# One form for all expert tiles in a mixture-of-experts decoder layer: rows stationary, weights moving 256 wide, one transpose back

### What does this kernel compute?

```python
topk_idx, topk_w = _route(tokens, router_weight, router_bias)     # tokens: 2048 x 256, 4 of 32 experts each
gate_vals = jax.nn.silu(jnp.einsum('th,eih->tei', tokens, gate_w))  # gate_w, up_w: 32 x 128 x 256
up_vals = jnp.einsum('th,eih->tei', tokens, up_w)
hidden_vals = gate_vals * up_vals
expert_out = jnp.einsum('tei,ehi->teh', hidden_vals, down_w)        # down_w: 32 x 256 x 128
sel = jnp.take_along_axis(expert_out, topk_idx[:, :, None], axis=1)
mixed = (sel * topk_w[:, :, None].astype(sel.dtype)).sum(1)
...
x = _layernorm(x + mixed + shared)
```

### Which lines change?

The gathered rows become the stationary operand of the gate and up products, and the gate and up weights of one expert move together, 256 columns wide: six matmuls for each tile in place of twelve. The weights' buffers are laid out anew for it (gate and up of one half of the depth in one buffer). The hidden values then have rows on the partitions, so a float32 transpose on TensorE, into the free half of the bank that the rows' transposes use, brings them back, and the split into high part and rest reads that bank. The routing weight is multiplied in together with gate and up; the eviction of the down product is a plain copy. A gathered buffer is released after the hidden values are formed, not after the down product. The lags from the split on grow by two steps (and the whole loop with them), and NT falls from 96 to 95.

```diff
-NT = NB * TOPK + NE
+NT = NE + NB * TOPK - 1
...
-        c.we_hi, c.we_lo = ([sb(f"{name}{j}", [P, 1 + j // 4, NE * EI], F16) for j in range(5)] for name in ("we_hi", "we_lo"))
+        c.we_hi, c.we_lo = ([sb(f"{name}{j}", [P, 2, NE * EI], F16) for j in range(KT + 1)] for name in ("we_hi", "we_lo"))
...
-    IX = 16
+    IX = 20
...
-    L_GT, L_GU, L_SILU, L_HI, L_DN, L_YO = 2, 4, 6, 7, 9, 10
+    L_GT, L_GU, L_SILU, L_TR = 2, 4, 6, 8
+    L_HI, L_DN, L_YO = 9, 11, 12
...
+    TR_BANK = [b[:, D:D + P] for b in banks[5:8]]
... SyncE
-            wait(sp, yo_r, n - G + 1)
+            if by_table(n - G):
+                sp.wait_ge(eh_r, n - G + 1)
+                sp.wait_ge(ix_r, n - G + 1)
             sp.dma_start(xg[:, n % G], c.x_rows[bass.ds(rows[n % REGS] if n >= NE else rows[n], P), :]).then_inc(gathered[n % G], 16)
... ScalarE
                 wait(act, gu_ps, n - U + 1)
+                if by_table(n - L_TR):
+                    act.wait_ge(ehlo_r, n - L_TR + 1)
                 act.activation(gT[:, n % U], GT_BANK[n % len(GT_BANK)], ACT.Copy).then_inc(gt_r, 1)
             n = i - L_HI
             if live(n, NT):
-                act.wait_ge(eh_r, n + 1)
                 wait(act, dn_ps, n - U + 1)
-                act.activation(eh_hi[:, n % U], eh[:, n % U], ACT.Copy).then_inc(ehhi_r, 1)
+                act.wait_ge(tr_ps, n + 1)
+                act.wait_ge(gt_ps, min(n + L_TR + 1, NT))
+                act.activation(eh_hi[:, n % U], TR_BANK[(n + L_TR) % len(TR_BANK)], ACT.Copy).then_inc(ehhi_r, 1)
... VectorE
-                dve.tensor_scalar(yo[:, n % YO], DN_BANK[n % 2][:, 0:D], xg_word(F32, n % G, 1), None, ALU.mult).then_inc(yo_r, 1)
+                dve.tensor_copy(yo[:, n % YO], DN_BANK[n % 2][:, 0:D]).then_inc(yo_r, 1)
...
-                dve.tensor_tensor(eh_lo[:, n % U], eh[:, n % U], eh_hi[:, n % U], ALU.subtract).then_inc(ehlo_r, 1)
+                dve.tensor_tensor(eh_lo[:, n % U], TR_BANK[(n + L_TR) % len(TR_BANK)], eh_hi[:, n % U], ALU.subtract).then_inc(ehlo_r, 1)
...
-                wait(dve, ehlo_r, n - U + 1)
-                dve.tensor_tensor(eh[:, n % U], GU_BANK[n % len(GU_BANK)][:, EI:2 * EI], eg[:, n % U], ALU.mult).then_inc(eh_r, 1)
+                wait(dve, tr_ps, n - U + 1)
+                dve.wait_ge(gathered[n % G], 16 * (n // G + 1))
+                dve.scalar_tensor_tensor(eh[:, n % U], GU_BANK[n % len(GU_BANK)][:, EI:2 * EI], xg_word(F32, n % G, 1), eg[:, n % U],
+                                         ALU.mult, ALU.mult).then_inc(eh_r, 1)
... TensorE
-                products(GU_BANK[n % len(GU_BANK)], lambda s_, k, m: E[s_][m * KT + k][:, 0, bass.ds(e, EI)], lambda s_, k, m: gT[:, n % U, s_, k], 2, P).then_inc(gu_ps, 1)
+                t = 0
+                for x_, y_ in ((0, 0), (1, 0), (0, 1)):
+                    for k in range(KT):
+                        done = pe.matmul(GU_BANK[n % len(GU_BANK)][:, 0:2 * EI].rearrange("p (m w) -> p m w", m=2), gT[:, n % U, x_, k],
+                                         E[y_][k][:, :, bass.ds(e, EI)], start=t == 0, stop=t == 5)
+                        t += 1
+                done.then_inc(gu_ps, 1)
+            wait(pe, gt_r, min(i - len(GT_BANK) + 1, NT))
+            if by_table(i - len(TR_BANK) - L_TR):
+                pe.wait_ge(ehlo_r, i - len(TR_BANK) - L_TR + 1)
+            n = i - L_TR
+            if by_table(n):
+                pe.wait_ge(eh_r, n + 1)
+                pe.transpose(TR_BANK[i % len(TR_BANK)], eh[:, n % U], ident[:]).then_inc(tr_ps, 1)
             n = i
             if live(n, NT):
                 pe.wait_ge(gathered[n % G], 16 * (n // G + 1))
-                wait(pe, gt_r, n - len(GT_BANK) + 1)
```

More of the change, by code:

```diff
@@ L1112, in pair @@
         def pair(parts, piece, n):
-            return parts[piece][:, :, 2 * n * EI:(2 * n + 2) * EI]
+            m, k = (slice(piece // KT, piece // KT + 1), piece % KT) if piece < 2 * KT else (slice(0, 2), KT)
+            return parts[k][:, m, 2 * n * EI:(2 * n + 2) * EI]
         def arrived(piece):
@@ L1830, in expert_layer, with by_table @@
     ix_r = sem("ix_r")
+    tr_ps = sem("tr_ps")
+    def by_table(n):
+        return live(n, NT)
     def on_sync(sp, dead):
@@ L1846, in on_sync @@
                     skip_runtime_bounds_check_because="the table's rows are at most NE * CAP")
-            wait(sp, yo_r, n - G + 1)
+            if by_table(n - G):
+                sp.wait_ge(eh_r, n - G + 1)
+                sp.wait_ge(ix_r, n - G + 1)
             sp.dma_start(xg[:, n % G], c.x_rows[bass.ds(rows[n % REGS] if n >= NE else rows[n], P), :]).then_inc(gathered[n % G], 16)
         for q in range(YO):
-            sp.wait_ge(stored[q], 16 * NT // YO)
+            sp.wait_ge(stored[q], 16 * len(range(q, NT, YO)))
         for n in range(NB):
@@ L1992, in on_tensor @@
     def on_tensor(pe):
[L1993 to L2002, removed]
         owners = [e * EI for e in range(NE)]
@@ L2041, in tile @@
                     pe.wait_ge(tab_ready, 2)
-                for t, (x_, y_) in enumerate(((0, 0), (0, 1), (1, 0))):
-                    done = pe.matmul(DN_BANK[n % 2][:, 0:D].rearrange("p (h w) -> p h w", h=2), H[x_][:, n % U], E[y_][4][:, :, bass.ds(e, EI)],
+                for t, (x_, y_) in enumerate(((0, 0), (1, 0), (0, 1))):
+                    done = pe.matmul(DN_BANK[n % 2][:, 0:D].rearrange("p (h w) -> p h w", h=2), H[x_][:, n % U], E[y_][KT][:, :, bass.ds(e, EI)],
                                      start=t == 0, stop=t == 2)
```

### What does the profiler show before the change?

The page is one execution under the profiler, slowest core; times in us unless marked ns, Lnnn a source line. Parts: engine busy times, 40 slices in busy tenths (PEclk is TensorE's granted clock), DMA queues, the critical chain, the costliest instruction groups (busy, mean ns, idle before and its releaser), DMA issues. The chain is left out here.

```text
span 756.4 us, 24831 instructions
## 1 busy us (share of the span) xinstructions
PE 624.1 (83%) x8098; PEld 521.3 (69%) x8098; DVE 537.2 (71%) x2069; ACT 539.5 (71%) x1558; POOL 520.1 (69%) x672
## 2 busy tenths in 40 slices
PE   2899999999998368887877878877579999999484
PEld 1678888888887257665765766766568887778263
DVE  3988988888886127688988978677527765555374
ACT  3889999999997169988888978675137765565122
POOL 4758999999989833546778787557406765665574
PEclk9999999999999759979999889699879999999787
DMA  9310000000000022242544444423965454554194
GB/s 297 109 31 2 3 2 4 2 16 22 2 3 3 1 78 70 79 127 65 175 128 146 149 135 133 128 92 130 223 174 140 137 155 144 156 166 120 60 343 166
DMA packets 57276, 77.84 MB, mean 103 GB/s; under 512 B 8504, under 2 KB 46656, under 8 KB 57024
## 3 DMA queue, kind: packets, MB, share of 16 engines
q1 hardware_dynamic: 44624, 54.91, 24.9%
q0 software_dynamic: 7680, 16.87, 6.6%
q10 hardware_dynamic: 4848, 4.47, 1.9%
HBM read 44.52 MB, written 27.49 MB: 95 GB/s over the span
## 5 line engine op out<-in xcount | busy, mean ns | idle before, releaser
L1864 POOL DMA_INDIRECT y_rows<-yo,ix x96 | 94.7, 986 | 76.1 <-DVE ix L1952 41.7
L517 ACT ACTIVATE sc<-sc,mn 128x128 f32<-128x128 f32 x256 | 83.1, 420 | 2.2 <-DVE mn L679 2.2
L1948 DVE TENSOR_SCALAR yo<-bank,hT 128x256 f32<-128x256 f32 x96 | 46.4, 483 | 52.7 <-PE bank L2043 51.9
L1999 PE MATMUL bank<-gT,we_hi 128*128 128x128 f16 x768 | 79.8, 219 | 4.4 <-DVE eh L1962 3.5
L1215 POOL DMA_INDIRECT x_rows<-rows,slot_ix x64 | 64.1, 1001 | 21.7 <-issue 17.3
L1284 ACT ACTIVATE scx<-bank,mnx 128x128 f32<-128x128 f32 x256 | 75.0, 447 | 5.5 <-DVE mnx L1378 5.4
L1186 POOL TENSOR_TENSOR we_lo<-east,we_hi 128x256 f16<-128x256 f32 (+1 forms) x80 | 59.5, 770 | 11.8 <-ACT we_hi L1258 11.6
L1999 PEld LDWEIGHTS bank<-gT,we_hi 128*128 (+1 forms) x768 | 52.3, 97 | 21.3 <-issue 12.7
L1887 ACT ACTIVATE gT<-bank 128x512 f16<-128x512 f16 x96 | 56.5, 592 | 11.1 <-PE bank L2031 11.1
L1892 ACT ACTIVATE eh_hi<-eh 128x128 f16<-128x128 f32 x96 | 29.9, 311 | 48.2 <-DVE eh L1962 48.2
L679 DVE CUSTOM_DVE_ANT_0 sc<-bank,rel 128x128 f32<-128x128 f32 x256 | 57.5, 285 | 0.8 <-issue 0.5
(11 more groups left out here) (298 smaller groups left out, 2422.7 us busy)
## 6 DMA issues: line engine op xcount, KB each, us to landing
hT<-x_rows SPq DMA_DIRECT2D x96, 129.0 KB, 2.5
east<-in_experts SPq DMA_DIRECT2D x32, 384.0 KB, 3.5
rows<-xhl SPq DMA_DIRECT2D x16, 512.0 KB, 4.5
hT<-y_rows SPq DMA_DIRECT2D x16, 512.0 KB, 5.3
x_rows<-padrow SPq DMA_DIRECT2D x21, 129.0 KB, 6.9
wst<-in_wcat SPq DMA_DIRECT2D x8, 256.0 KB, 6.5
cst<-in_ctx_t SPq DMA_DIRECT2D x16, 128.0 KB, 3.4
out<-fin ACTq DMA_DIRECT2D x16, 128.0 KB, 4.3
```

The costliest lines, as they stand in the source:

```text
L517: done = act.activation(sc[:, g, j], sc[:, g, j], ACT.Exp, bias=mn[:, n % 2, g, j:j + 1], scale=-1.0)
L1864: pool.indirect_dma_start(c.y_rows, bass.IndirectOffsetOnAxis(ap=ix[:, n % IX], axis=0), yo[:, n % YO], None, bounds_check=NDEST - 1, oob_ ...
L1948: dve.tensor_scalar(yo[:, n % YO], DN_BANK[n % 2][:, 0:D], xg_word(F32, n % G, 1), None, ALU.mult).then_inc(yo_r, 1)
L1999: done = pe.matmul(o[:, m * width:(m + 1) * width], lhs(x_, k, m), rhs(y_, k, m), start=t == 0, stop=t == 5)
```

### How long did it take before?

| | |
|---|---|
| time, median of 3 runs | 756.36 us (754.49 to 757.66) |
| the profiled execution's own time | 758.18 us |
| its span | 756.4 us |
| TensorE matmul busy | 624.1 us (83%) |
| TensorE weight load busy | 521.3 us (69%) |
| VectorE busy | 537.2 us (71%) |
| ScalarE busy | 539.5 us (71%) |
| GpSimd busy | 520.1 us (69%) |

### What was expected?

The prediction took TensorE to bound the expert stage. Its terms, +4.2, -10.1, -1.5 and +2.6 us, make -4.8 us from 756.4 us, so 751.6 us; it predicted 752 us, range 746 to 760.

### Did it help?

Faster: a run takes 1.5% less time than it did.

The kernel after takes 745.73 us (median; 741.69 to 745.84) against 757.01 us (754.49 to 758.31) for the kernel before: ratio 0.9845, 95% interval 0.9817 to 0.9873, or 11.3 us less by the medians. The profiled execution has a span of 743.9 us.

What follows compares the result with a forecast made beforehand.

Steps and rivals of the forecast that it cites:

- a table tile: Expert stage, tile whose expert comes from the table: 1.56 us before, forecast -0.29 + 0.13 = -0.16 us, 63 times, -10.1 us.
- known tiles: Expert stage, 32 tiles whose expert is known beforehand: gate/up stays about 0.66 us, +0.13 us each, +4.2 us.
- the drain: End of the expert stage: two tiles more, scattered by GpSimd at 1.28 us each, +2.6 us.
- the 96th tile: Expert stage: one tile no longer processed, -1.5 us.
- given back by the addresses: Gate/up products with register addresses: six on the moving side hide them, 0.96 to 0.67 us a tile.
- the transpose's 0.13 us: One added float32 transpose per tile on TensorE: about 0.11 us in a stream, 0.13 us with a partly exposed load.
- The mechanism named: Gate/up on TensorE: the extra 0.30 us comes from issuing twelve weight loads with register addresses, hidden on the moving side.
- The handover between ScalarE and VectorE: Rounded hidden, its rest, next copy from the shared bank: about 1.2 us a tile, under TensorE's 1.4.
- The way to a slower kernel: Addresses cost as much when moving, or the ScalarE/VectorE chain sets the pitch: +10 us, 766 us; slower 0.18.

### Why the direction was right and the size too small

**The main cause.** The kernel gained 11.3 us (757.01 to 745.73 us) because a tile whose expert comes from the table needs four register operations on TensorE's queue for the addresses of its gate and up weights, where it needed eight. The four that went were worth 0.05 us each of the tile's 1.57 us. With the old form kept and only those operations cut from eight to four (both halves computed from the gate's weights) the kernel took 743.86 us (756.55 us beside it for the kernel before), and a table tile 1.374 us in place of 1.569 us; the change itself brought it to 1.351 us. With constants in place of registers the old form ran table tiles at 1.258 us, the pitch of the known ones, and took 736.43 us. The rest of the change about cancels: known tiles +2.1 us, the drain +2.45 us, one tile less.

**Why the next four cost less.** The price of 0.05 us holds between eight operations and four. From four to none the old form gained only 0.116 us (1.374 to 1.258 us), with the two operations of the down products gone as well, and the new form's table tile is just 0.036 us longer than its known tile (1.351 against 1.315 us). The traces show two limits. In every run with registers the queue starts one register operation 0.113 us after the last (median), so eight for gate and up, two for down and the three waits for other engines among them take about 13 x 0.113 = 1.47 us by an estimate, nearly the whole 1.569 us; with four the same estimate gives 9 x 0.113 = 1.02 us, and the queue has time to spare. What comes last then is VectorE: a gate/up group may only start when the hidden values that free its PSUM bank are written. In the timeline, VectorE's product and the next gate/up group, in the kernel after and then in the kernel before:

```profile
630.43 0.34 DVE L1975 SCALAR_TENSOR_TENSOR eh<-bank,hT,eg 128x128 f32<-128x128 f32 x1
...
631.02 0.60 PE L2029 MATMUL bank<-we_hi,gT 128*128 x4
...
631.82 0.34 DVE L1975 SCALAR_TENSOR_TENSOR eh<-bank,hT,eg 128x128 f32<-128x128 f32 x1
...
632.40 0.61 PE L2029 MATMUL bank<-we_hi,gT 128*128 x4
```

```profile
642.29 0.28 DVE L1962 TENSOR_TENSOR eh<-bank,eg 128x128 f32<-128x128 f32 x1
...
643.08 0.44 PE L1999 MATMUL bank<-gT,we_hi 128*128 128x128 f16 x4
...
643.94 0.28 DVE L1962 TENSOR_TENSOR eh<-bank,eg 128x128 f32<-128x128 f32 x1
...
644.67 0.44 PE L1999 MATMUL bank<-gT,we_hi 128*128 128x128 f16 x4
```

After, the group starts 0.24 us behind VectorE's product in 50 of 56 ordinary table steps; before, the distance is 0.44 us in the median and changes from tile to tile, which speaks against VectorE as the limit there. That the path over VectorE sets the new pitch is read from these distances; no run changed it.

**The step that was mis-sized: a table tile.** The prediction gave it -0.16 us, 63 times, and -1.5 us for the 96th tile, together -11.6 us. The stretch from tile 32 to the last shrank by 15.0 us: the 59 ordinary steps fell by 0.20 us on average (1.551 to 1.348 us over the whole stretch), the three steps with a register reload by 0.49 us each (2.88 to 2.38 us), and one step went. The forecast of -0.16 us was -0.29 us, given back by the addresses, and +0.13 us for the transpose. The runs, in the steps between tiles 49 and 63, give 0.197 us back for four operations (1.584 to 1.387 us, the new form with twelve products of 128 columns, "narrow" below, and eight operations and then four) and 0.036 us for the wider products (1.387 to 1.351 us, four operations in both), 0.233 us together. They charge 0.015 us for the transpose and all else of the change (1.569 to 1.584 us, eight operations in both). So the transpose's 0.13 us is the term that failed; what was given back was put too high, and the two errors partly cancelled. That the reload steps fall by more than an ordinary step was not in the sum; they took 2.85 to 2.88 us on average in the two kernels with eight operations and 2.38 to 2.43 us in the three with four.

**The mechanism named was only half right.** The prediction put the 0.30 us down to the issue of twelve weight loads with register addresses, and counted on the moving side to hide them. The register addresses were the cause, but neither the loads nor the side were: with twelve narrow products on the moving side a table tile took 1.584 us, as slow as before, and with the same twelve but half of the address operations 1.387 us. What costs is the computing of an address, once for each weight piece that a tile's products use. The list of the gate/up line's instructions by kind shows 448 such operations, 32 ns each, and 64 of a second kind in the trace of the kernel before; the timeline and the groups by busy time leave register instructions out. "Perfetto Trace Analysis" in the Trainium skill (Sequencer-only Instruction) says that the profiler reports such an instruction's execution alone and neither its wait nor what follows it. The traces agree: 32 ns are recorded, and the next such operation starts 113 ns after the last; which unrecorded part takes that time, no run shows.

**The transpose was charged in full, and cost less.** The prediction took 0.13 us for each tile on the path. The transpose back does take 0.11 us of TensorE's stream. But a known tile grew by 0.065 us (1.257 to 1.322 us from tile 8 to tile 31; +2.1 us over 32 tiles where +4.2 us were forecast). The old form left a gap of 0.07 us ahead of every second known tile's gate/up group (its steps alternate between 1.22 and 1.29 us, and the prediction's 1.28 us is the longer kind), which the new form has not; that is about 0.03 us a tile. The wide products give back about 0.02 us more: with twelve narrow ones in the new form a known tile takes 1.336 us, with six wide ones 1.315 us. In a table tile the transpose, with all else of the change but the operations and the width, cost next to nothing: 1.584 against 1.569 us with the narrow products and eight operations, 1.387 against 1.374 us with four. A likely reading is that work of the array fills time in which the array waits anyway; no run took the transpose alone out.

**The drain was right.** Two more tiles stood behind the last gate/up group: +2.6 us forecast from GpSimd's 1.28 us a scatter, +2.45 us measured.

**The handover between ScalarE and VectorE held nothing up by its copies.** The new chain (rounded hidden, its rest, the next copy from the shared bank) was put at 1.2 us a tile and so under TensorE's pitch. From 605 to 690 us TensorE waited for that copy only three times, 2.7 us in all, at the register reloads (total us, times, longest):

```profile
PE bank L2029 <- ACT gT L1898: 2.7, 3, 0.9
```

The wait for VectorE's hidden values, which the new form's table tiles do show, was not among what the prediction weighed.

**The way to a slower kernel did not come.** The prediction's strongest case against itself had register addresses cost as much on the moving side, or the handover set the pitch, so that table tiles stay at 1.56 us and known ones rise to it, with 766 us. Its first condition, addresses that cost the same on the moving side, was true; that there are half as many kept it from happening. With the number put back by twelve narrow products the kernel took 762.18 us.

**The speed of narrow products.** In a known tile of the kernel before twelve 128-column products with their weight loads took 0.66 us, 55 ns each, at a granted clock of 1.00 (2.4 GHz). "TensorE: Matmul & The Clock Gate" in the Trainium skill (Back-to-back issue gap) gives about 81 ns for such a pair in a stream and about 56 ns for a single matmul's gap. The trace agrees with the second figure here, with a new weight load ahead of each product; by the first, an estimate from the page's figure, twelve would have taken 0.97 us, and the change would have looked like a gain in known tiles too, which it was not.

### What carries over to other kernels?

Where weights are chosen by a register, count the distinct addresses that a tile's products use, not the products or their width: here the four addresses that went were worth 0.05 us a tile each, and cutting eight to four was worth 10.5 us where only that was cut (762.18 to 751.66 us with the narrow products in the new form). Such a price holds only while the queue is the limit: the next four were worth 0.03 us each at most. Look for register operations by listing a line's instructions by kind, since busy times leave them out. The next limits are close: at 1.35 us a tile the way over VectorE, and with TensorE at 1.26 us a tile (constants in place of registers) GpSimd's scatters, 1.29 us apart, set the end of the stage.

### What did the runs show that was not expected?

An address operation recorded with 32 ns is followed by the next one only after 113 ns, and four of them lengthened a tile of 55 ns products by 0.195 us and 0.197 us, on either side. A full float32 transpose, 0.11 us of TensorE's stream by itself, and all else of the change but operations and width lengthened a table tile by 0.013 to 0.015 us. And the time up to the first expert tile, in code that differs only in the layout of the weights' buffers, moved between 557.17 and 562.75 us from one profiled execution to the next, so a difference of 2 us between two traces is read from the stage and not from the span.
